# A Mamba-2 scan in which odd steps activate z before the convolution's first taps, and all turns are written out straight

**Trace summary.** How to read it: one execution, slowest core, us unless ns; L and a number is a source line. 1 busy time by engine, 2 the same in 40 slices (tenths; PEclk the granted TensorE clock), 3 DMA queues, 4 the chain that set the end, 5 groups by cost and what they waited for, 6 DMA issues and landing times. The chain is left out here.

```text
span 2615.7 us, 61034 instructions
## 1 busy us (share of the span) xinstructions
PE 2376.2 (91%) x20923; PEld 1879.6 (72%) x20924; DVE 2127.3 (81%) x4187; ACT 1743.3 (67%) x3178; POOL 1623.4 (62%) x1442
## 2 busy tenths in 40 slices
PE   3627479999999999999999999999999999999997
PEld 3525467777777777777777777777777777777775
DVE  7785378887888878888889888888888788888886
ACT  1414367776777767777777777677777777777775
POOL 3127546666666666666666666667676666666664
PEclk9958789999999999999999999999999999999999
DMA  5828650000000000000012111100000000000002
GB/s 179 310 70 222 162 113 19 16 19 17 20 12 16 13 24 11 24 12 24 11 32 82 51 39 52 51 12 24 12 24 11 25 12 24 12 16 20 16 19 66
DMA packets 97763, 123.94 MB, mean 47 GB/s; under 512 B 13392, under 2 KB 73834, under 8 KB 97002
## 3 DMA queue, kind: packets, MB, share of 16 engines
q1 hardware_dynamic: 81414, 97.78, 11.7%
q0 software_dynamic: 10256, 13.11, 3.1%
q10 hardware_dynamic: 5780, 9.02, 1.2%
HBM read 83.56 MB, written 44.71 MB: 49 GB/s over the span
## 5 line engine op out<-in xcount | busy, mean ns | idle before, releaser
L1327 POOL TENSOR_TENSOR xdec<-xdt,gr 128x512 f32<-128x512 f32 x257 | 268.2, 1044 | 755.9 <-DVE xdt L1550 722.1
L1543 DVE SCALAR_TENSOR_TENSOR conv<-psX,gr,conv 128x256 f32<-128x256 f32 x1548 | 659.7, 477 | 40.4 <-ACT conv L1409 38.9
L1425 ACT ACTIVATE psSeg<-psSeg 128x512 f32<-128x512 f32 x516 | 300.4, 582 | 422.1 <-PE psSeg L1749 419.5
L1778 PEld LDWEIGHTS psYd<-xdt,dec 128*64 128x64 f32 x8192 | 262.0, 138 | 186.8 <-issue 186.8
L1564 DVE TENSOR_TENSOR dec<-psSeg,CBT_e 128x512 f32<-128x512 f32 x516 | 352.1, 682 | 16.6 <-ACT psSeg L1425 15.8
L1344 POOL TENSOR_TENSOR y<-y,zs 128x512 f32<-128x512 f32 x256 | 331.3, 1294 | 20.1
L1341 POOL TENSOR_TENSOR y<-y,xt 128x512 f32<-128x512 f32 x256 | 330.5, 1291 | 0.0
L1610 DVE TENSOR_TENSOR acc<-acc,psSO 128x256 f32<-128x256 f32 x241 | 101.1, 420 | 254.8 <-PE psSO L1813 254.8
L1778 PE MATMUL psYd<-xdt,dec 128*64 128x64 f32 x8192 | 297.9, 226 | 1.5 <-issue 1.5
L1409 ACT ACTIVATE conv<-psX,gr 128x256 f32<-128x256 f32 x516 | 276.6, 564 | 3.9 <-issue 1.8
L1331 POOL TENSOR_TENSOR xt<-xt,gr 128x512 f32<-128x512 f32 x257 | 268.3, 1044 | 0.0
(11 more groups left out here) (265 smaller groups left out, 5488.8 us busy)
## 6 DMA issues: line engine op xcount, KB each, us to landing
wexp<-in_w_expert SPq DMA_DIRECT2D x32, 384.0 KB, 4.4
wst<-in_L_attn_W_in ACTq DMA_DIRECT2D x16, 512.0 KB, 3.6
wst<-in_L_attn_W_out SPq DMA_DIRECT2D x16, 512.0 KB, 3.9
wst<-in_L_attn_W_in SPq DMA_DIRECT2D x16, 512.0 KB, 3.7
gr<-grp_dram SPq DMA_DIRECT2D x17, 272.0 KB, 2.8
grp_dram<-grp SPq DMA_DIRECT2D x1, 4352.0 KB, 14.4
odd_dram<-zrow SPq DMA_DIRECT2D x1, 4224.0 KB, 26.9
segL<-acs_dram SPq DMA_DIRECT2D x260, 12.0 KB
```

Of the source, the lines that this page charges most:

```text
L1327: nc.gpsimd.tensor_tensor(xdec[n % 2][:, :, :], xdt[n % 2][:, :, :], per_head(n, 2), ALU.mult).then_inc(xdec_ok, 1)
L1425: nc.scalar.activation(psSeg[:, :, :], psSeg[:, :, :], ACT.Exp).then_inc(exp_ok, 1)
L1543: nc.vector.scalar_tensor_tensor(cacc[q % 2][:, j, :], x_bank(G, q, j)[:, k:k + SEG], const(q, j, k), cacc[q % 2][:, j, :], ALU.mult, ALU. ...
L1778: mm = nc.tensor.matmul(psYd[t0:t0 + P // 2, h, :], dec[(n // SG) % 2][:, n % SG, h, t0:t0 + P // 2], xdt[n % 2][:, h, :], start=True, sto ...
```

**Old kernel.**

- time, median of 3 runs: 2616.74 us (2616.59 to 2617.74)
- the profiled execution: 2617.49 us, span 2615.7 us
- TensorE matmul (PE) busy: 2376.2 us, 91% of the span
- TensorE weight load (PEld) busy: 1879.6 us, 72%
- VectorE (DVE) busy: 2127.3 us, 81%
- ScalarE (ACT) busy: 1743.3 us, 67%
- GpSimd (POOL) busy: 1623.4 us, 62%

**Computes.**

```python
zxbcdt = hidden_states @ W_in                       # 64 heads of 64 columns, state of 128
z, xBC, dt = split(zxbcdt)
xBC = silu(sum(xp[:, k:k + Ls, :] * conv_w[k] for k in range(4)) + conv_b)
x, Bt, Ct = split(xBC)
dt = clip(softplus(dt + dt_bias), 0, 100);  A = -exp(A_log);  xdt = x * dt
Lmat = where(tri, exp(segment sums of dt * A), 0)   # the decay inside a chunk
Y_diag = (C B^T * Lmat) @ xdt                       # inside a chunk
Y_off  = C @ state_in * decay                       # from the chunks before
y = (Y_diag + Y_off + x * D) * silu(z)
y = y * rsqrt(mean(y * y) + EPS) * norm_weight
out = y @ W_out
```

**Patch.** Three things are changed. In odd steps ScalarE runs `silu_z(G, n + 1)` ahead of both first taps, and VectorE runs `weigh(G, n + 2, 1)`, the product with the exponential, ahead of its first own tap. All 8 turns are written out on every engine, so no hardware loop is left. The split of units 4 to 7 moves from before the first turn into its even steps 0, 2, 4 and 6, and TensorE no longer waits for all units ahead of the first turn.

```diff
     def turns(eng, step):
-        with eng.Fori(0, TURN_B - 1) as G:
-            for n in range(STEPS):
-                step(G, n, 0)
-        for G in (TURN_B - 1, TURN_B):
+        for G in range(TURNS):
             for n in range(STEPS):
                 step(G, n, G // TURN_B)
-        with eng.Fori(TURN_B + 1, TURNS - 1) as G:
-            for n in range(STEPS):
-                step(G, n, 1)
-        for n in range(STEPS):
-            step(TURNS - 1, n, 1)
...
     def x_bank(G, q, j):
-        return flat((psYo, psYd)[j]) if ahead(G) and q % 2 else psX[:, j, :]
+        return flat((psYo, psYd)[j]) if ahead(G) and q < 4 and q % 2 else psX[:, j, :]
...
ScalarE, step:
                     if G == TURN_B - 1 and n >= NC:
                         unit_high(1, n // 2 - NC // 2)
+                    if G == 0 and n < 2 * (UNITS - 4):
+                        unit_high(0, 4 + n // 2)
                     decay(G, n + 3, 0)
...
                 else:
                     decay(G, n + 2, 1)
+                    silu_z(G, n + 1)
                     first_tap(G, n + 4, 0)
                     first_tap(G, n + 4, 1)
-                    silu_z(G, n + 1)
                     x_tok(G, n + 1)
...
ScalarE, before the turns:
-            for m in range(4, UNITS):
-                unit_high(0, m)
...
VectorE, step:
                 even = n % 2 == 0
+                if not even:
+                    weigh(G, n + 2, 1)
                 tap_k(G, n + 4, 1)
                 if even:
                     weigh(G, n + 2, 0)
-                else:
-                    weigh(G, n + 2, 1)
                 tap_k(G, n + 4, 2)
                 tap_k(G, n + 4, 3)
...
+                if G == 0 and n < 2 * (UNITS - 4) and even:
+                    unit_low(4 + n // 2)
                 add_out(G, n)
...
VectorE, before the turns:
-            for m in range(4, UNITS):
-                unit_low(m)
...
TensorE, before the turns:
-            pe.wait_ge(xl_ok, UNITS)
```

More of the change, by code:

```diff
@@ L1124, in scan @@
     heads = lambda a: a[:, 0:GC].rearrange("p (h d) -> p h d", h=GH)
-    ahead = lambda G: isinstance(G, int) and G == 0
-    new_seq = lambda G, n: isinstance(G, int) and NC * 2 * TURN_B <= NC * 2 * G + n < NC * 2 * TURN_B + NC
+    ahead = lambda G: G == 0
+    new_seq = lambda G, n: NC * 2 * TURN_B <= NC * 2 * G + n < NC * 2 * TURN_B + NC
     unit = lambda a, m: a[:, :, KC - 1 + m * SEG:KC - 1 + (m + 1) * SEG]
@@ L1244, in turn @@
                     a = m + 2
-                    past = isinstance(G, int) and a >= SEGS and (G + 1) % TURN_B == 0
+                    past = a >= SEGS and (G + 1) % TURN_B == 0
                     gi = 0 if past else 2 * G + a // (SEGS // 2) - NG * sq
@@ L1260, in turn @@
                         load_x(nxt)
-                    if isinstance(G, int) and G == TURN_B - 1:
+                    if G == TURN_B - 1:
                         if gl == 1:
@@ L1266, in turn @@
                             keep_acc(k - 2)
-                    if isinstance(G, int) and G == TURN_B:
+                    if G == TURN_B:
                         if m < 2:
@@ L1296, in _ @@
                 load_unit(0, m)
[L1297 to L1303, removed]
+            for G in range(TURNS):
+                turn(G, G // TURN_B)
         @block.gpsimd
@@ L1463, in step @@
                     x_tok(G, n + 1)
-                    squares(G, n, 0 if isinstance(G, int) and G == TURN_B and n == 0 else sq)
+                    squares(G, n, 0 if G == TURN_B and n == 0 else sq)
                     decay(G, n + 2, 1)
                     y_high(G, n)
-                    if isinstance(G, int) and G == TURN_B - 1 and n >= NC:
+                    if G == TURN_B - 1 and n >= NC:
                         unit_high(1, n // 2 - NC // 2)
+                    if G == 0 and n < 2 * (UNITS - 4):
+                        unit_high(0, 4 + n // 2)
                     decay(G, n + 3, 0)
-                    if isinstance(G, int) and G == TURN_B and n == 2:
+                    if G == TURN_B and n == 2:
                         act.wait_ge(f_chain, 2)
@@ L1604, in add_out @@
                 a = acc[:, chunk(n - 1), :]
-                if isinstance(G, int) and G == TURN_B and 1 <= n <= NC:
+                if G == TURN_B and 1 <= n <= NC:
                     j = (n - 1) // 2
@@ L1656, in step @@
                         low_out(group(G, n) + 1, 1 - gpar(n), i)
-                if isinstance(G, int) and G == TURN_B - 1 and n >= NC and even:
+                if G == TURN_B - 1 and n >= NC and even:
                     unit_low(UNITS + n // 2 - NC // 2)
+                if G == 0 and n < 2 * (UNITS - 4) and even:
+                    unit_low(4 + n // 2)
                 add_out(G, n)
-                if isinstance(G, int) and G == TURN_B:
+                if G == TURN_B:
                     if n == 1:
```

**Outcome.** The kernel now needs 4.1% more time.

The changed kernel takes 2723.7 us (median of 4 runs, 2720.78 to 2725.45) against 2616.66 us before (4 runs, 2615.86 to 2617.74): 1.0408 times as long, with a 95% interval from 1.039 to 1.0426. The profiled execution's span is 2721.1 us. TensorE does the same work (2381.1 us busy, 2376.2 before) in a longer span: its share falls from 91% to 88%.

A forecast was written before the change was run, and what follows sets the result against it. TensorE was taken to bound the kernel from 353 us on. Stalls on S of 123 us, less about 8 us for loop tops and prologue, gave 2616.7 + 115 = 2732 us, between 2695 and 2757.

The forecast's parts named there:

- The delay per odd step: TensorE's output product in odd steps: a stall on the late state S of about 1.0 to 1.1 us.
- 112 such steps: Odd steps with a state update, 112 of 128: each charged 1.1 us, 123 us in all.
- The hardware loops: Loop tops and prologue: 6.2 us of waits at psT vanish, four casts leave for about 2 us; about 8 us saved.
- The gain at z: TensorE's wait for activated z in psZ: 11.0 us removed, but swallowed in odd steps by the stall on S.
- The other side: S is not what binds, VectorE's idle time absorbs the slip: 2597 us; chance of faster by over 0.2%: 0.07.

**Why the prediction was right, and which of its terms were mis-sized.**

**The main cause.** Activating z ahead of the first taps makes the kernel slower, as forecast. With only that order put back, and all else of the change kept, the kernel took 2595.42 us instead of 2723.7 us. Between the exponential and z, ScalarE has to load another table: 1.28 us, then 0.5 us of z before the next instruction starts. These now stand ahead of the first taps, which begin 1.90 us later in the odd step, and VectorE can't begin its own taps without them. In the odd step at 889 us it sat idle for 1.48 us, and then ran xdt, both operations on y and the state S late. TensorE's output product may not overwrite psSO before VectorE has read S out of it, and waited 111 times for about 1.0 us, 110.5 us in all; before the change, 9.0 us. Weighing first is no cause of the loss: with z first and the weighing put back behind VectorE's first tap, one run took 2801.57 us, since the weighing then no longer fills a part of that idle time.

**That S is what binds was shown from the other side too.** When VectorE used its idle time for the product with the old state, which otherwise stands between its taps and S, S came earlier, the wait on it fell from 1.01 us to 0.21 us in the odd steps compared, and the time fell from 2723.7 to 2653.69 us with z still first.

**The delay per odd step was forecast as 1.0 to 1.1 us**, from 1.90 us for load and z, less 0.68 us of weighing, less 0.21 us of slack. Odd steps went from 8.36 to 9.62 us, or 1.26 us. The term was a little short: the weighing fills only 0.60 us from start to start, and S must be written and seen before TensorE starts: after the change the output product began 0.74 us behind S's start (895.93 to 896.67), so the real slack in the kernel before was 877.62 - (876.73 + 0.74) = 0.15 us. With these, 1.90 - 0.60 - 0.15 = 1.15 us. The other 0.11 us lies in the product itself: its first four matmuls took 0.58 us until the next began (896.67 to 897.25), where they took 0.47 us before (877.62 to 878.09). Before, their first weight load began 0.12 us ahead of them; behind the stall it began together with them.

**The forecast charged 112 such steps with 123 us; both orders together cost 127.3 us** (2723.7 against 2596.38 us with both put back and the turns still written out). That agreement is in part luck, since two errors offset each other. The steps were dearer than forecast (112 x 1.26 = 141 us), but some steps had waits of their own that the longer odd steps now swallow: of the 16 chunks of a sequence, the odd step of chunk 9 was 8.95 us already, so it lost only 0.67 us, and the even steps of chunks 4 and 10 became 0.23 and 0.44 us shorter than with both orders put back. Against that, the steps of chunks 0 and 15 became 0.33 and 0.19 us longer. Summed over the 16 groups, the medians of all steps rise by 129 us.

**The hardware loops were sized too low.** The forecast took 6.2 us for three loop tops (the jumps from the end of a loop's body back to its start), from the idle time ahead of the transpose behind each, and 2 us for the prologue, what runs before the first turn. Writing the turns out and moving the split saved 18.5 us. The trace before shows what was missed: the step up to a loop top took 10.45 us where its like took 8.24, and the step behind it 11.45, 12.01 and 9.46 us where the like took 8.33. That is 6.7 + 7.9 = 14.6 us for three loop tops, more than half of it behind the gaps. A part of that is TensorE's clock: behind the first two tops the granted clock fell (to 0.56 in 920 to 924 us behind the second), and the step lost 3.1 and 3.7 us; behind the third, with a gap of 2.09 us, it stayed at 1.00, and the step lost 1.1 us. In the stretch behind the first top, 636 to 640 us, the granted clock was 0.50, the lower of the two levels; just before the top it was 1.00:

```profile
628.00:632.00 4.00, 3.39 (x28) 3.09 (x26) 1.81 (x4) 2.01 (x4) 3.92 (x4) 1.00 0.03 8
632.00:636.00 4.00, 2.56 (x30) 2.24 (x30) 1.31 (x3) 3.25 (x7) 0.29 (x1) 0.68 0.04 8
636.00:640.00 4.00, 3.66 (x16) 2.13 (x14) 3.27 (x8) 0.58 (x1) 0.07 (x1) 0.50 0.00 0
640.00:644.00 4.00, 4.00 (x30) 3.47 (x29) 2.24 (x4) 1.17 (x2) 3.92 (x4) 0.97 0.17 30
```

(Columns: the stretch, its length, busy time of PE, PEld, DVE, ACT and POOL with counts, the granted clock, the DMA share, GB/s.) TensorE had been idle for 2.04 us at 633.44 us. The prologue's part is less sure: the scan's first step began at 352.91 us before, at 349.03 us with both orders put back, but at 351.84 us with only z put back. The forecast of 2732 us thus came near 2723.7 us with one term 4 us low and another 10 us low on the saving.

**The gain at z was lost at another place than forecast.** The forecast had the stall on S swallow the 11.0 us that TensorE waited for the activated z. But 16 of those 17 waits, 10.4 us, stood in the steps of chunk 15, which write no state and have no stall on S. There TensorE could begin its product for z 2.47 us into the step instead of 3.19 (medians), and its transpose of y came at 3.74 us instead of 3.76. That transpose writes psT, out of which ScalarE must first copy the transposed x to xt, and this copy stands behind z and both first taps in either order. So the waits for z became 16 waits for xt, 8.6 us.

**The other side**, that VectorE's slip would be absorbed in its idle time, did not come about. VectorE did have idle time, 250.6 us in all before the accumulate in the kernel before, but it lies behind S in the program, and S was late before it could be used.

**What to carry to other kernels.**

Before an instruction is moved ahead on an engine, price all that goes ahead with it, here a table load of 1.28 us for an activation of 0.60 us, and follow the engines fed by what is pushed back until one of them meets the bounding engine again. Idle time helps only where it lies ahead of that meeting point: 0.15 us of slack at S counted, not the idle time behind it. A wait that the profile names is worth removing only if the bounding engine's next fixed point moves: here, where the waits for z had stood, it moved by 0.02 us.

**What the runs showed that I had not expected.**

A loop top cost about 4.9 us in this kernel (14.6 us for three): some 2.2 us in the step before it, and 1.1 to 3.7 us in the step behind it, the least where the granted clock of TensorE stayed at 1.00. At two of the three tops ScalarE loads the table for the exponential one instruction earlier than in the written-out turns, ahead of its first tap, which so starts later; at the third the load stands behind that tap, as in the written-out turns:

```profile
913.23 1.28 ACT L1409 ACT_TABLE_LOAD   x1 [1.89 <-issue]
```

The Trainium skill, on the page "Runtime: NRT & Kernel Launch", section "Instruction fetch mechanics", says that a taken branch out of the window of loaded code has to wait for its code to be fetched, and that this is a reason to write loops out. The idle time of 2.04 us at the loop top, and its absence in the written-out turns, agree; that it is the fetch of code and not another cost of the loop is not shown by any run here.

The Trainium skill, on the page "ScalarE: Activation LUTs", section "What ACT_TABLE_LOAD costs", gives about 1283 ns for the load and, with a drain, 2.66 us for a change of tables. The load agrees with 1.28 us here. The drain does not show in the odd step after the change: the exponential ended at 889.12 us, the load began at 889.14 and z at 890.43, so the change of tables took 1.31 us.
